# Patch rows made during the landmark solve, a rebuilt recurrence, and square-root normalisations in a twelve-stage transformer kernel

**Trace summary.** The page is one execution under the profiler, slowest core; times in us unless marked ns, Lnnn a source line. Parts: engine busy times, 40 slices in busy tenths (PEclk is TensorE's granted clock), DMA queues, the critical chain, the costliest instruction groups (busy, mean ns, idle before and its releaser), DMA issues. The chain is left out here.

```text
span 4856.8 us, 85109 instructions
## 1 busy us (share of the span) xinstructions
PE 3788.2 (78%) x30810; PEld 2820.3 (58%) x30810; DVE 2849.8 (59%) x5298; ACT 1952.5 (40%) x4189; POOL 1050.6 (22%) x936
## 2 busy tenths in 40 slices
PE   7999999999999570599993669799993137869476
PEld 5777787877777350466662346566661025646354
DVE  2555555555554775422224766477777964877773
ACT  2333333333332550133332334388883334654323
POOL 0000000000000430300002046555552233210460
PEclk7999999999999785699996889899996568989677
DMA  3111111111111141300002032222210000000000
GB/s 75 46 47 44 48 48 44 48 48 44 48 49 33 64 147 64 127 1 0 0 4 51 5 124 109 87 67 71 71 58 3 0 5 3 0 12 0 8 2 23
DMA packets 186195, 210.11 MB, mean 43 GB/s; under 512 B 18560, under 2 KB 176224, under 8 KB 178528
## 3 DMA queue, kind: packets, MB, share of 16 engines
q1 hardware_dynamic: 185952, 206.85, 13.7%
HBM read 181.59 MB, written 24.95 MB: 43 GB/s over the span
## 5 line engine op out<-in xcount | busy, mean ns | idle before, releaser
L3528 PE MATMUL c_psO<-c_pt,c_vc 128*128 128x512 f32 x1024 | 482.1, 593 | 2.5 <-ACT c_ot L3615 2.5
L3500 PE MATMUL c_psS<-c_kc,c_qt 128*128 128x257 f32 x2048 | 465.9, 380 | 0.9 <-issue 0.9
L3500 PEld LDWEIGHTS c_psS<-c_kc,c_qt 128*128 128x128 f32 x2048 | 381.2, 190 | 66.8 <-issue 17.4
L3607 ACT ACTIVATE c_sc<-c_psS,c_mx 128x257 f32<-128x257 f32 x512 | 215.3, 473 | 486.9 <-DVE c_mx L3665 486.9
L3654 DVE COPY c_qt<-c_psQ 128x512 f32<-128x512 f32 x248 | 170.8, 689 | 399.7 <-PE c_psQ L3485 399.7
L508 PEld LDWEIGHTS f_psY<-f_w_down,f_hT 128*128 128x128 f32 x2560 | 302.3, 192 | 64.3 <-issue 50.5
L551 ACT ACTIVATE f_hT<-f_psH,f_b_up 128x512 f32<-128x512 f32 x320 | 215.0, 688 | 288.8 <-PE f_psH L498 284.0
L3444 POOL COPY c_z<-c_sc 128x8 f32<-128x8 f32 x128 | 24.4, 191 | 1401.5 <-DVE c_sc L3677 1401.5
L498 PE MATMUL f_psH<-f_xs,f_w_up 128*128 128x512 f32 x640 | 309.8, 620 | 18.9 <-ACT f_hT L551 18.9
L3485 PEld LDWEIGHTS c_psQ<-XT,c_m 128*128 128x128 f32 x1984 | 260.1, 191 | 106.2 <-issue 104.4
L2236 POOL TENSOR_TENSOR x_sc<-x_sc,x_rec 128x1156 f32<-128x1156 f32 x128 | 270.5, 2113 | 208.3 <-DVE x_rec L2502 208.3
(11 more groups left out here) (705 smaller groups left out, 7736.2 us busy)
## 6 DMA issues: line engine op xcount, KB each, us to landing
c_kc<-in_ctxT SPq DMA_DIRECT2D x128, 257.0 KB, 3.2
c_vc<-in_ctx SPq DMA_DIRECT2D x128, 256.0 KB
g_wide<-g_w_dram SPq DMA_DIRECT2D x32, 1024.0 KB, 8.3
x_kc<-in_ctxT SPq DMA_DIRECT2D x32, 512.0 KB, 4.4
x_vc<-in_ctx SPq DMA_DIRECT2D x64, 256.0 KB
l_k_dram<-l_dist SPq DMA_DIRECT2D x32, 256.0 KB, 3.4
l_q_dram<-l_turn SPq DMA_DIRECT2D x8, 1024.0 KB, 9.9
y_pt<-l_q_dram SPq DMA_DIRECT2D x8, 1024.0 KB, 6.0
```

The costliest lines, as they stand in the source:

```text
L3500: mm = pe.matmul(psS[:, r, 0:KEYS], qt[:, b // BT, half, b % BT, r * G:(r + 1) * G].rearrange("p h i -> p (h i)"), kc[:, b // 2 % 2, b % 2 ...
L3528: mm = pe.matmul(psO[:], vc[:, slot, c % 2, t, half * P:(half + 1) * P], pt[:, c % 2, t], start=(t == 0), stop=(t == 1))
L3607: act.activation(sc[:, b % 2, r, 0:KEYS], psS[:, r, 0:KEYS], ACT.Exp, bias=mx[:, b % 2, r:r + 1]).then_inc(exp_done, 1)
```

**Timings so far.**

- median of 3 executions: 4869.6 us (4857.14 to 4869.73)
- profiled execution: its own time, its span: 4858.75 us, 4856.8 us
- busy: PE, PEld, DVE, ACT, POOL: 3788.2, 2820.3, 2849.8, 1952.5, 1050.6 us
- landmark solve: first issue of a load, first load of the stage after: 1838.60, 1965.04 us
- patch stage: first issue of a load, first bn_stats of the stage after: 2544.81, 2626.1 us
- recurrence: first bn_stats of its normalisation, first scan, first bn_stats of the stage after: 3653.4, 3692.8, 3959.4 us

**Computes.**

```python
def _layernorm(x, axis=-1, eps=1e-05):
    return (x - mean) / jnp.sqrt(var + eps)

# layers 1 and 3, cross attention, the part on the patches
h_patch = rmsnorm(patch_embeds, g_init)          # patch_embeds = ctx
bidx = jnp.cumsum(patch_lens, axis=1) - 1        # (128, 257)
boundary_mask = zeros.at[rows, bidx].set(1)      # (128, 32)
...                                              # s: decaying sum over the patches
plug = jnp.clip(jnp.cumsum(boundary_mask, axis=1) - 1, 0, plen - 1)
return depool[rows, plug] + h

# layer 2 attention, one step of the recurrence; run forwards and backwards
q = jnp.maximum(p, u + kk)
e1, e2 = jnp.exp(p - q), jnp.exp(u + kk - q)
out = (e1 * a + e2 * vv) / (e1 * b + e2)
q2 = jnp.maximum(p + w, kk)
f1, f2 = jnp.exp(p + w - q2), jnp.exp(kk - q2)
a, b, p = f1 * a + f2 * vv, f1 * b + f2, q2
```

**Patch.**

`normalise`: the power on POOL is replaced by a square root on ACT, a reciprocal on DVE and one Newton step on DVE; the tiles are taken as 16 + 16 and no longer as 20 + 12. `depool` is gone as a stage; its operations stand in `landmark_solve`, on ACT, PE and POOL with a little on DVE, and the rows go to DRAM, from where `depooled` loads them in layer 1. `layer2_attn`: the exponents are clipped differences of one quantity, `lead`; both directions are brought over one denominator; the products go to DVE; the chunks are pipelined.

```diff
 def normalise(...):
-    PARTS = ((0, 20), (20, TILES))
+    PARTS = ((0, 16), (16, TILES))
-                    g.tensor_tensor(rstd[:, part], var2[:, 0, part], expo[:, part], ALU.pow)...
+                def roots(p):       # ACT
+                    act.activation(root[:, used, lo:hi], var2[:, used, lo:hi], ACT.Sqrt).then_inc(root_done, 1)
+                def invert(p):      # DVE, each waiting for the one before
+                    v.reciprocal(here, root[:, used, part])
+                    v.tensor_tensor(fix, here, here, ALU.mult)
+                    v.tensor_tensor(fix, fix, var2[:, used, part], ALU.mult)
+                    v.tensor_scalar(fix, fix, -0.5, 1.5, ALU.mult, ALU.add)
+                    v.tensor_tensor(here, here, fix, ALU.mult).then_inc(scale_done, 1)
+                    v.tensor_tensor(shift[:, 0, part], nmean[:, part], scale[:, part], ALU.mult).then_inc(ready, 1)
...
+                act.activation(root[0:1, 0, 0:1], k.ident[0:1, 0:1], ACT.Sqrt).then_inc(warmed, 1)
 def layer1_xattn(k):
-    depool(k)
-    depooled(k, "d1", "L1_xattn")
+    depooled(k, "d1", "L1_xattn", k.dr_dram)      # loads k.DR from DRAM beside its normalisation
 def landmark_solve(...):
+    hp = k.XT
             def _(sp):
                 sp.dma_start(rr[:].rearrange("p i h d -> p i (h d)"), r_dram).then_inc(rr_loaded, 16)
+                sp.dma_start(lens_i[:], k.a["mask_BxS2_if0"]).then_inc(dp_loaded, 16)   # and slot, part, decay
+                patches(0)                          # 512 tokens' patches, two buffers
+                patches(1)
                 fetch(sp)
+                for c in range(2, CHUNKS):
+                    sp.wait_ge(hp_ready, (c - 1) * TC)
+                    patches(c)
+                sp.wait_ge(plug_ready, 1)
+                sp.dma_start(plug_dram, plug[:]).then_inc(plug_stored, 16)
+                sp.wait_ge(plug_stored, 16)
+                spread(0)                           # plug_dram to 128 partitions, two buffers
+                spread(1)
+                for c in range(CHUNKS):
+                    if c + 2 < CHUNKS:
+                        sp.wait_ge(mixed, c + 1)
+                        spread(c + 2)
+                    sp.wait_ge(rows_ready, c + 1)
+                    sp.dma_start(dr_dram[:, c * CHUNK:(c + 1) * CHUNK], rows[:, c % 2]).then_inc(rows_stored[c % 2], 16)
                 sp.wait_ge(solved, 1)
...
+            def _(act):
+                for l in range(S + 2):              # 32 positions against 257 sums
+                    if l < S:
+                        distance(l)                 # Abs
+                    if l >= 2:
+                        hits(l - 2)                 # Relu, summed
+                squares(0)
+                for c in range(1, CHUNKS):
+                    squares(c)
+                    rows_of_patches(c - 1)          # scaled copies, after POOL's power
+                rows_of_patches(CHUNKS - 1)
+                onehot(0)                           # Abs, Relu on 512
+                for c in range(CHUNKS):
+                    if c + 1 < CHUNKS:
+                        onehot(c + 1)
+                    copy_mix(c)
+                    if c:
+                        copy_rows(c - 1)
+                copy_rows(CHUNKS - 1)
             def _(v):
+                v.wait_ge(dp_loaded, 16 * 4)
+                ...                                 # the sums, five operations; sums_ready
                 v.wait_ge(loaded, 32)
...
                 for m in range(S // RUN):
                     guarded(any_i[0:1, m:m + 1], lambda: run(eliminate, range(m * RUN, (m + 1) * RUN)))
+                    if m == 0:
+                        plugs()                     # waits for all hits; the plugs, four operations
 def layer2_attn(k):
+    peaks(j):   scan pk<-w_step,kk;  lead = pk(before) - kk            # DVE
+    weights(j): f2,f1,e2,e1 = Exp(-Relu(+-lead + w or u))              # ACT, 4 Relu + 4 Exp
+    sums(j):    f2v = f2*vv;  scan den;  scan num;  e2v = e2*vv        # DVE
+                low = e1*den + e2;  top = e1*num + e2v
+    mix(j):     cross = low(fwd)*low(bwd);  ahead, back = top*low crosswise   # DVE, 512 wide
+                1/cross;  (ahead + back)*0.5*gate*(1/cross)
+                for j in range(CHUNKS):             # DVE
+                    if j + 1 < CHUNKS:
+                        peaks(j + 1)
+                    if j >= 2:
+                        add(j - 2)
+                    sums(j)
+                    if j:
+                        mix(j - 1)
```

More of the change, by code:

```diff
@@ L130, in normalise @@
         var2 = sb(f"{name}_var2", [P, 2, TILES])
-        rstd = sb(f"{name}_rstd", [P, TILES])
-        total = sb(f"{name}_total", [P, TILES])
+        root = sb(f"{name}_root", [P, 2, TILES])
+        fix = sb(f"{name}_fix", [P, 2, TILES])
+        rs = sb(f"{name}_rs", [P, 2, TILES])
         more = sb(f"{name}_more", [P, TILES])
         shift = sb(f"{name}_shift", [P, 2, TILES])
-        expo = sb(f"{name}_expo", [P, TILES])
         cols = sb(f"{name}_cols", [P, 2])
@@ L156, in normalise @@
         turning = add_to is None
-        scale = total if twice else rstd
         both = twice and (keep is not None or residual)
+        used = slice(0, 2) if both else slice(1, 2) if twice else slice(0, 1)
+        rstd, scale = rs[:, 0], rs[:, 1 if twice else 0]
         LINKS = 5
-        DVE_CHUNKS = range(1, CHUNKS, 2)
         def tile_of(t, n):
@@ L191, in _, with take, variances @@
             def _(v):
-                for p, (lo, hi) in enumerate(PARTS):
-                    part, at = slice(lo, hi), p * LINKS
+                def take(lo, hi):
                     for n in range(lo, hi):
                         v.bn_stats(stats[:, n:n + 1, :], tile_of(src, n)).then_inc(stats_done, 1)
+                def variances(p):
+                    lo, hi = PARTS[p]
+                    part, at = slice(lo, hi), p * LINKS
                     v.wait_ge(stats_done, hi)
@@ L207, in _ @@
                     v.wait_ge(link, at + 5)
+                    if both or not twice:
+                        v.tensor_scalar(var2[:, 0, part], var[:, part], eps, None, ALU.add).then_inc(var_done, 1)
                     if twice:
@@ L210, in _ @@
                             .then_inc(var_done, 1)
-                    if both or not twice:
-                        v.tensor_scalar(var2[:, 0, part], var[:, part], eps, None, ALU.add).then_inc(var_done, 1)
+                def invert(p):
+                    lo, hi = PARTS[p]
+                    part, at = slice(lo, hi), p * 4
+                    here = rs[:, used, part]
+                    v.wait_ge(root_done, p + 1)
+                    v.reciprocal(here, root[:, used, part]).then_inc(newton, 1)
+                    v.wait_ge(newton, at + 1)
+                    v.tensor_tensor(fix[:, used, part], here, here, ALU.mult).then_inc(newton, 1)
+                    v.wait_ge(newton, at + 2)
+                    v.tensor_tensor(fix[:, used, part], fix[:, used, part], var2[:, used, part], ALU.mult)\
+                        .then_inc(newton, 1)
+                    v.wait_ge(newton, at + 3)
+                    v.tensor_scalar(fix[:, used, part], fix[:, used, part], -0.5, 1.5, ALU.mult, ALU.add)\
+                        .then_inc(newton, 1)
+                    v.wait_ge(newton, at + 4)
+                    v.tensor_tensor(here, here, fix[:, used, part], ALU.mult).then_inc(scale_done, 1)
+                    v.wait_ge(scale_done, p + 1)
+                    v.wait_ge(mean_done, p + 1)
+                    v.tensor_tensor(shift[:, 0, part], nmean[:, part], scale[:, part], ALU.mult).then_inc(ready, 1)
                 def apply(c):
                     out = rows_out(c)
-                    v.wait_ge(ready, part_of(c))
                     v.wait_ge(mean_done, part_of(c))
+                    v.wait_ge(scale_done, part_of(c))
                     if turning and c >= BANKS:
@@ L236, in affine @@
                     v.wait_ge(applied[c], TC)
[L237 to L238 removed]
+                    v.tensor_tensor(out, out, bcast(rows[:, 0, :], 1, TC), ALU.mult).then_inc(scaled, 1)
+                    v.wait_ge(scaled, c + 1)
                     if add_to is not None:
@@ L255, in store @@
                         v.tensor_copy(to, psT[:, c % BANKS]).then_inc(stored[c], 1)
+                take(*PARTS[0])
+                variances(0)
+                lo, hi = PARTS[1]
+                take(lo, lo + 4)
+                invert(0)
+                take(lo + 4, hi)
+                variances(1)
                 if by_rows or by_cols:
@@ L259, in _ @@
                 if by_rows:
-                    for c in range(CHUNKS):
+                    affine(0)
+                    invert(1)
+                    for c in range(1, CHUNKS):
                         affine(c)
                 else:
-                    apply(1)
                     apply(3)
[L265 to L268, removed]
+                    invert(1)
```

(266 more changed lines are left out.)

447 lines of the change are left out of this document (185 added, 262 removed).

**Predicted.** The prediction took the kernel as a chain of twelve layers whose stage lengths add unless another engine fills them, the changed places not bound by TensorE. Savings 58 + 62 + 27 = 147 from 4869.6 gave about 4723 us, range 4680 to 4775.

**After the run.** The edit saved 2.9% of the run time.

The changed kernel took 4726.1 us (median); its time is 0.9705 of the time before, with a 95% interval of 0.969 to 0.9721. One of its four executions was slow (6024.28 us, at a mean granted clock of 0.63 where the others had 0.885 to 0.892): it counts in the median and not in the ratio, which compares the three others (4714.03 to 4735.38 us) with executions of the kernel before. The profiled execution took 4716.81 us, its span is 4715.0 us, 141.8 us less than before. Busy times after: PE 3800.5, DVE 2772.6, ACT 2065.0, POOL 898.3 us.

The account below looks back on a forecast made before the run.

Parts of the forecast that it names:

- 58 for the patch work: Patch stage of 83 us disappears into the landmark solve, which ends 25 us later: net 58 us saved.
- 62 for the recurrence: Recurrence of 269 us falls to 204, 188 for its chunks plus some 16 for filling and draining: 62 to 65 saved.
- 27 for the normalisations: Sixteen normalisations each swap a POOL power of 3.53 us for a root and DVE operations: about 1.7 us saved each.
- The forecast's sum for a chunk of 512 tokens: In the recurrence, the new DVE operations sum to about 23.5 us a chunk, where a chunk had cost 33.6 us.
- the reciprocal: In the recurrence, the reciprocal falls from 992 elements, 6.35 us, to 512, about 3.3 us.
- The two products that ran on POOL go to DVE: In the recurrence, a scan took 3.52 us beside POOL products, 2.28 with POOL idle; those products go to DVE.
- The late start of DVE: In the landmark solve, DVE first waits for four small loads queued behind the 2.4 MB right-hand sides: about 10 us.
- The way to slower: Patch chain on ACT outlasts the landmark solve by over 170 us, giving about 4890 us; chance of slower 0.03.

**Why the prediction was right.**

The main cause of the outcome is that time was taken out of stretches that nothing else filled: the recurrence, where DVE was busy 245 of 267 us, lost 62 us of DVE's busy time, and the patch stage, 81 us long, went beside the landmark solve, which grew by only 31. Undone one at a time, the rebuilt recurrence cost 71 us, the moved patch work 44 us and the new normalisations 23 us, 138 of the 143 us that the change gave. The forecast was 4723 us, a saving of 147 from 58 for the patch work, 62 for the recurrence and 27 for the normalisations; the measured time is 4726.1. That the total came so near is in part luck. In the traces the three terms measure 50, 65 and about 22 us; the patch work and the normalisations gave 13 us less than forecast, and the recurrence 3 more, with some 4 at its start that the forecast had left out; and the forecast set out from 4869.6 us, where later executions of the kernel before have a median near 4860.

- *The rebuilt recurrence saves 62 to 65 us.* Right: 266.6 us became 201.5. DVE was busy 245 of those 266.6 us before, and 183 of 201.5 after, so 62 of the 65 us are less busy time of DVE, not better overlap; 18 of them are scans that took less time each. The forecast's sum for a chunk of 512 tokens, 23.5 us, was met (23.3 between the same scans of two chunks). The forecast named the reciprocal (50.8 to 26.7 us in all) and the scans (79.5 to 61.1), but not the largest piece: five DVE passes that made the exponents, 47.8 us, became one of 9.5, and ACT, which had time, took over the clipping. Another 6.7 us came from the start, against the run with the old recurrence alone, and the forecast had left it out. Of these, 3.9 us are the change's: from the end of the projections to the first scan it was 5.1 us and is 1.2, since the first scan now waits for the keys alone and no longer for the last of six inputs. Nearly all the rest, 2.7 us, is the granted clock, which was 0.50 during the projections of that run and 1.00 in the trace of the changed kernel; two other runs with the new recurrence also had 0.50 there.
- *The two products that ran on POOL go to DVE, and the scans beside them get faster.* Right, and shown: with the two products put back on POOL alone the kernel took 4731.75 us (ratio 0.9742 against 0.9705) and that stage 13.8 us more, although DVE had 19.3 us less to do. The Trainium skill, "SBUF — State Buffer", section "Who interferes with whom", states that a DVE instruction with two SBUF inputs contends with a POOL instruction that reads SBUF, and that the contention is an exclusive lock. The traces agree: in that run a DVE product of 1.18 us, started 2.29 us before POOL's end, took 3.33 us. The gain was not whole: the scan of the denominators still took 3.35 us in six of the eight chunks, and 2.28 in the other two, because POOL's remaining addition runs into it.
- *Patch work moved into the landmark solve, net 58 us: a stage of 83 us goes, and the solve ends 25 us later.* The mechanism was right, one term was too small: the solve grew by 30.9 us where 25 had been estimated, and the stage that went had 81.3, so the net is 50.4 in the traces. The late start of DVE, behind the small loads, was 10.2 us, as forecast. The tail behind the solution was 19.5 us. Each chunk's plugs (the patch row that each token takes) were loaded only when a buffer came free, ACT waited 2.6 to 4.6 us a chunk for them, and the stores of the solution stood behind the row stores in the same queue. With the plugs of all chunks loaded without waiting for a buffer, and nothing else altered, the kernel took 4707.78 us (0.9671), and that stage lost 20.1 us.
- *Sixteen normalisations save 1.7 us each, 27 in all.* The total was near: with the old form put back alone the kernel took 4748.96 us, 23 us more. The even share was wrong. From first bn_stats to last transpose the twelve plain ones gained 0.5 to 1.4 us, about 1 on the mean, and the two with two scales 4.6 and 5.1; of the two whose result TensorE does not turn, the stretch up to the next normalisation became 1.5 us shorter and 0.8 us longer. In the plain form the first part is ready 2.8 us sooner, but the second, larger one now waits for ACT, whose root stands behind two applications and a store.
- *The way to slower: the patch chain on ACT outlasts the solve by 170 us, because every load and store is waited for in turn.* The waits were there, 4.1 to 4.5 us for the patches of each of six chunks and 2.6 to 4.6 for the plugs, but most of them passed while the solve still ran: the chain outlasted it by 19.5 us.

**What to carry to other kernels.**

Stage by stage sums from a profile carry far where stages are joined by barriers: add the new operations of the engine that is busy nearly all of a stage, at durations from rows, and check how POOL's operations lie beside DVE's before moving work between the two. Work moved into another stage's idle engines is free only while its chain of small waits ends before that stage does, and a queue that serves both in program order makes the shorter one wait. A share per call should be taken from each form of a helper, not from one row for all. A stage that gets shorter in one trace may owe it to the clock: compare the same instructions in a run that has the same code there.

**What the runs showed of the hardware that was not expected.**

- The mixture stage of layer 0, with the same matmuls in every run, took 515.0 to 524.8 us: 0.98 of full speed on the mean in the profile after, 0.96 before. Windows of 50 us in its second half show mostly 0.97 in the profile before and 1.00 in the one after; the run with all plugs loaded at once, whose code for this stage is that of the changed kernel, took 524.7 us for it, where the changed kernel took 515.9. The two levels are 1.2 and 2.4 GHz, 0.50 and 1.00 of full speed; stages with pauses on TensorE show means between them (0.54 in the solve). So some 8 us of the difference of the two spans belong to no part of the change, and 6 us went the other way in the stage ahead of the solve (0.84 before, 0.81 after).
- A change of ACT's function table cost 1.28 us: in the recurrence the load began 0.02 us after a Relu ended, and the next exponential 0.01 us after the load. The Trainium skill, "ScalarE: Activation LUTs", section "What ACT_TABLE_LOAD costs", gives the same load and about as much again for a drain; no drain shows in these rows.
